# Second tail of a macaron block: each group's row gather waits for the expert products four groups ahead

**Trace summary.** One profiled execution on the slowest core, in us unless ns is written; L12 is line 12 of the kernel. 1 busy time (PEld: TensorE's weight loads), 2 busy tenths in 40 slices (PEclk: granted clock), 3 DMA queues, 4 the chain that ended last, 5 costly groups with the idle time before them and its releaser, 6 DMA issues. The chain is left out here.

```text
span 2553.6 us, 44413 instructions
## 1 busy us (share of the span) xinstructions
PE 2207.6 (86%) x15218; PEld 1319.4 (52%) x15220; DVE 1953.6 (77%) x5108; ACT 1521.2 (60%) x3101; POOL 963.1 (38%) x1045
## 2 busy tenths in 40 slices
PE   6999997986499689999999999999997999994770
PEld 4666665875255334444444444444384666663660
DVE  4777776579598688898889898888564777777692
ACT  3444442456144359999999999999912444441561
POOL 2677663477344500000000000000023667763576
PEclk8999998999799879999999999999998999997895
DMA  3332251672355645654445555555063222121452
GB/s 105 100 105 79 70 182 58 223 241 89 111 169 169 158 91 104 110 102 95 97 103 104 109 100 96 100 102 107 20 206 99 67 75 75 53 80 58 131 172 92
DMA packets 244671, 281.43 MB, mean 110 GB/s; under 512 B 41808, under 2 KB 212880, under 8 KB 243808
## 3 DMA queue, kind: packets, MB, share of 16 engines
q1 hardware_dynamic: 217712, 218.02, 34.5%
q0 software_dynamic: 16384, 50.35, 6.1%
q10 hardware_dynamic: 10352, 10.23, 1.4%
HBM read 190.63 MB, written 94.16 MB: 112 GB/s over the span
## 5 line engine op out<-in xcount | busy, mean ns | idle before, releaser
L2160 DVE CUSTOM_DVE_ANT_0 banks<-banks,attn_bias 128x128 f32<-128x128 f32 (+7 forms) x1024 | 759.7, 778 | 110.2 <-PE banks L1867 84.0
L2073 ACT ACTIVATE attn_probT<-banks 128x512 f32<-128x512 f32 x1152 | 623.4, 623 | 61.6 <-PE banks L1884 51.3
L1867 PE MATMUL banks<-attn_kst,attn_qst 96*128 96x512 bf16 (+3 forms) x1536 | 421.6, 336 | 22.8 <-DMA attn_qst<-qparts 13.1
L1884 PE MATMUL banks<-attn_qst,attn_kst 99*128 99x256 bf16 (+3 forms) x2176 | 412.0, 281 | 15.6 <-ACT attn_probT L2073 7.1
L2218 POOL CAST attn_lowp<-attn_lowT 128x32 bf16<-128x32 f32 x64 | 13.5, 211 | 851.4 <-DVE attn_lowT L2168 851.4
L1906 PE MATMUL banks<-attn_probT,attn_vb 128*32 128x256 f32 (+3 forms) x4352 | 315.8, 400 | 8.2 <-ACT attn_probT L2073 7.6
L1884 PEld LDWEIGHTS banks<-attn_qst,attn_kst 99*128 99x128 bf16 x2176 | 187.0, 98 | 170.6 <-ACT attn_probT L2073 55.6
L420 PE MATMUL banks<-ffn_xT,winT 128*128 128x512 f32 x512 | 246.8, 605 | 4.6 <-DVE ffn_w L689 1.7
L1867 PEld LDWEIGHTS banks<-attn_kst,attn_qst 96*128 96x128 bf16 x1536 | 117.6, 97 | 255.1 <-DVE attn_low L2160 157.5
L2061 ACT COPY banks<-attn_biasT 128x512 f32<-128x512 f32 x384 | 228.4, 630 | 28.6 <-DMA attn_biasT<-neardT 22.0
L836 POOL TENSOR_TENSOR ffn_xs<-ffn_xs,own 128x512 f32<-128x512 f32 x128 | 134.4, 1060 | 252.9 <-DVE ffn_xs L677 149.4
(11 more groups left out here) (252 smaller groups left out, 4065.9 us busy)
## 6 DMA issues: line engine op xcount, KB each, us to landing
rows<-ffn_xs SPq DMA_DIRECT2D x64, 512.0 KB, 4.7
attn_qst<-qparts SPq DMA_DIRECT2D x384, 64.0 KB, 3.0
attn_kst<-kparts SPq DMA_DIRECT2D x186, 128.0 KB, 5.2
ffn_xs<-in_L_ffn_w_dram SPq DMA_DIRECT2D x16, 1024.0 KB, 12.1
attn_biasT<-neardT SPq DMA_DIRECT2D x128, 128.0 KB, 5.4
attn_bias<-neard SPq DMA_DIRECT2D x128, 128.0 KB, 2.2
qparts<-qkv_part SPq DMA_DIRECT2D x32, 384.0 KB, 2.8
kparts<-qkv_part SPq DMA_DIRECT2D x32, 384.0 KB, 2.8
```

Source lines behind the costliest of these rows:

```text
L1867: mm = nc.tensor.matmul(score[k % 2][:, a:e], qst[0:K6, u, half, hh, ii * P:(ii + 1) * P], kst[0:K6, u, hh, a:e], start=True, stop=True)
L1884: mm = nc.tensor.matmul(tbank[t % 3][:, at:at + nb * P], kst[:, u, hh, j * P:(j + 1) * P], qst[:, u, half, hh, x:x + nb * P], start=(k == ...
L2073: nc.scalar.activation(probT[:, g % 2, i, 0:w], tbank[t % 3][:, 0:w], ACT.Exp, scale=-1.0).then_inc(s_exp, 1)
L2160: nc.vector.tensor_tensor_reduce(out=part, in0=part, in1=bias[:, hh, T - w:T], scale=1.0, scalar=BIG, op0=ALU.add, op1=ALU.min, accum_out= ...
```

**Timings so far.**

- Time, median of 3 runs: 2553.77 us (2550.66 to 2554.94)
- The profiled execution: 2555.29 us, span 2553.6 us
- Busy in the span: PE, DVE, ACT, POOL: 86%, 77%, 60%, 38%
- POOL on the chain that ended last, from 2200 us on: gathers (L1047), scatters (L1065): 17.2%, 17.3%
- Gather of one tile, from issue to landing, median: 3.8 us
- 2403 to 2464 us: DVE busy, POOL busy, DMA share: 58.3 of 61 us, 46.5 of 61 us, 0.72

**Task.**

```python
y1 = _ln(x + _mha(x, ...)) * ln1_g + ln1_b
gates = jax.nn.softmax(y1 @ wg, axis=-1)
idx = jnp.argmax(gates, axis=-1)                 # expert of each row
loc = ...                                        # place of the row in its expert
keep = loc < cap
h = jnp.einsum('ecd,edf->ecf', disp, w1) + b1[:, None, :]
y = jnp.einsum('ecf,efd->ecd', h, w2) + b2[:, None, :]
out = jnp.where(keep[:, None], gate_val[:, None] * y[...], 0.0)
y2 = _ln(y1 + out) * ln2_g + ln2_b
```

**Patch.** In the second tail GpSimd waits, ahead of the gathers of each group from the fifth on (n = 4), until the products of group n - 4 are done.

```diff
                 if turn == 0 and n >= 12:
                     pool.wait_ge(s_w12ps, n - 7)
                     pool.wait_ge(s_acc, n - 7)
+                if turn and n >= 4:
+                    pool.wait_ge(s_zps, 2 * (n - 3))
                 gather(n)
             for n in range(NG):
                 pool.wait_ge(s_fin, n + 1)
```

**Estimate beforehand.** The prediction took GpSimd's issuing to bound the second tail. The last group's gathers would start at 2466.75 instead of 2459.48, so 2553.8 + 7.3 = 2561.1 us; expected 2561 us, range 2558 to 2565 us.

**Outcome.** Change in run time: +0.28%.

The changed kernel takes 2560.59 us (median of 29 runs, 2553.32 to 2566.68) against 2553.58 us before (median of 30 runs, 2547.69 to 2558.88): 7.0 us more, a ratio of 1.0028 with a 95% interval of 1.0022 to 1.0034.

The account below looks back on a forecast made before the run.

Parts of the forecast that it names:

- GpSimd's issuing bounds the tail, so a delay goes to the end in full: Second tail: GpSimd issues 64 gathers, then 64 scatters without a break; any last-gather delay reaches the end in full.
- The gathers go at 5.0 us a group, the products at 6.3, so only the last hold counts: Second tail: products set the pace, waits don't add up; sixteenth group's gathers held from 2459.48 until 2465.90, 6.4 us later.
- The products are not held back: Second tail: the last group's rows would land at about 2474.5, ahead of its transposes' start at 2478.50.
- A restart behind another engine costs GpSimd 0.85 us: GpSimd's start after waiting for another engine: 0.85 us, taken from cast to first gather, 0.3 us of it the usual gap.
- Faster products once gathers are spread out: Second tail: products at 5.8 us a group instead of 6.3, twelfth done 2.5 us earlier, time 2558.5 us; same: 0.18.

**Why the prediction was right.**

**The main cause.** The change makes the kernel 7.0 us slower (2560.59 against 2553.58 us, ratio 1.0028, 1.0022 to 1.0034) because it holds GpSimd's last four gathers until the twelfth group's products are done, and GpSimd's row of gathers and scatters is what ends the kernel. Counted from the first gather of the second tail, the last group's gathers start at 83.77 us in place of 76.40, and the last scatter at 169.11 us in place of 162.03.

**"GpSimd's issuing bounds the tail, so a delay goes to the end in full": right.** The 7.37 us of delay at the last group became 7.08 us at the last scatter. With the last group's wait alone, 6.0 us there became 5.75 us. No scatter waited for the rows that it stores: after the change VectorE's last addition ended at 2503.61 us, and the last group's scatters began at 2546.96 us, 43 us later. The view of the chain that ended last must not be taken as further evidence. On the page of the changed kernel its shares are

```profile
PE 14%; DVE 5%; POOL 2%; issue 2%; ACT 1%; DMA 0%; DVEq 0%; POOLq 0%; ACTq 0%
```

where POOL had 5% before and DVE 3%. The chain leaves GpSimd for VectorE at one scatter:

```profile
2485.79 0.97 POOL L1067 DMA_INDIRECT out_dram<-ffn_xs,ffn_inv  x1 [0.30 <-DVE ffn_xs L1449]
```

This is the first scatter of the fourth group. By the program it waits for VectorE's fourth addition, which ended at 2434.95 us; the one named ended at 2485.78 us by chance and is the twelfth. The 0.30 us ahead is the gap that every scatter has, so nothing was waited for here, and the path through VectorE ahead of it is no path of this kernel. TensorE's products did hold the gathers, as the starts above show; the shares don't show it.

**"The gathers go at 5.0 us a group, the products at 6.3, so only the last hold counts": right.** The products' pace wins from the tenth group on: its first gather was held for 0.4 us, and the last group's gathers were 7.37 us late. With eleven of the twelve waits taken out and only the last group's left, the kernel still took 2559.52 us (ratio 1.0023, 1.0014 to 1.0033). With eleven waits that look five groups back instead of four it took 2554.71 us (1.0002, 0.9993 to 1.001). So neither the number of waits nor the instruction costs anything that these runs can measure; the time at which the last of them is met does. And most of the gap of pace is VectorE's: without its multiplication by the gain the products went at 5.32 us a group in place of 6.30, no wait held, and the changed kernel was 0.6 us behind the unchanged one with the same work left out (167.00 against 166.37 us from first gather to last scatter, one trace each). What sets the 5.32 us stays open.

**"The products are not held back": right, with less to spare than it seems.** They took 31.53 us for five groups, 31.52 before. But with the wait set three groups back the kernel took 2577.1 us, 23.6 us more (1.0083), and not the 13.7 us that one more group of hold gives by itself: TensorE turns group n + 1 over before it multiplies group n, so gathers and products then wait for each other in a loop. TensorE's mean granted clock was 0.85 of full speed there from 2405 to 2440 us, against 1.00, so the lower clock may have a part in the difference beside the loop; no run parts them.

**"A restart behind another engine costs GpSimd 0.85 us": mis-sized.** It was read from the first gather after the index table. Behind TensorE's products the gather began 0.28 us after their modelled end. The term was 0.57 us too large; it was made up by products that ended 0.67 us later against the first gather in the profiled run (83.49 against 82.82 us). The products were late from the first group on: the first group's, behind two idle stretches of 4.6 and 3.6 us, took 5.66 us at a mean granted clock of 0.64 of full speed (a mix of the two levels, 1.2 and 2.4 GHz), in the profile of before, behind 4.6 and 3.2 us, 4.70 us at 0.77, and with the last wait alone 4.25 us at 0.85. Each is one execution, and the end of the twelfth group's products varies with it: 83.49, 82.82 and 82.16 us. Behind the hold, GpSimd's row to the last scatter was 0.29 us shorter than before (85.34 against 85.63 us). So 7.3 us in the prediction against 7.0 measured is partly luck.

**"Faster products once gathers are spread out": did not happen.** The DMA share fell from 0.73 to 0.62 (2420 to 2455 us), and the products' pace stayed at 6.30 us: VectorE was busy for 34.1 of these 35 us after the change and 34.0 before.

**What to carry to other kernels.**

Where one engine issues an unbroken row of transfers to the end, a wait put into that row costs at best nothing. Several waits don't add up: for each, compare the time at which the row reaches it by itself with the time at which it is met; the one that is latest sets the price, and here that was the last. How far back such a wait looks is paid in groups at the slower side's pace (four back cost 7.0 us, five back nothing that could be measured). When it comes closer than the distance by which the consumer works ahead, producer and consumer wait for each other in turn, and the price is more than one group's pace higher (three back cost 23.6 us where 13.7 were expected). Six long gathers with 0.9 us each looked like a cost here and were none, since they fell inside holds: with all earlier waits taken out, 5.75 of the 7.08 us stayed.

**What the runs showed of the hardware.**

A gather or scatter of GpSimd that began 0.1 us or more into one of VectorE's 128x1024 operations, whose two operands are both in SBUF, was held until that operation ended. It then ended 0.81 us or a little more after VectorE's operation: in the changed kernel the gather from 2459.14 us, 0.18 us into the addition below, took 1.87 us; in the runs without the multiplication one that began 0.10 us into it took 1.95 us and one at 0.49 us took 1.55 us. Those that began with it or up to 0.04 us into it were not held, and then VectorE's operation took 1.25 to 1.29 us in place of 1.22. Those that began 0.2 us ahead of it took 0.94 to 1.05 us, near their usual time, and VectorE's operation took its usual 1.22 or 1.23 us. GpSimd's gather and VectorE's addition in the changed kernel:

```profile
2459.14 1.87 POOL L1047 DMA_INDIRECT ffn_xs<-rows,ffn_inv  x1 [0.70 <-PE banks L1280]
```

```profile
2458.96 1.22 DVE L1449 TENSOR_TENSOR ffn_xs<-ffn_xs 128x1024 f32<-128x1024 f32 x1
```

When both 128x1024 operations were left out, no gather or scatter was held, though VectorE's other operations ran on. The kernel before is nearly free of this by a coincidence of pace: five gathers take 6.3 us, as long as one group of VectorE, so the two keep step. From 2420 to 2460 us two gathers of each five began 0.2 us ahead of the multiplication or the addition, one in the last 0.2 us of the addition and two outside both. Only one gather, at 2414.47 us, was held to 1.87 us, and one scatter took 1.12 us. Left without the multiplication, VectorE's round fell to 5.3 us, the two slid against each other, and the kernel got slower by 0.2% (2557.47 against 2551.68 us) with less work. Its nine long gathers and scatters took 5.6 us more than as many of the usual 0.95 and 0.97 us, the two long ones of the kernel before 1.1 us; the tail grew by 4.3 us. The Trainium skill's page "SBUF — State Buffer", section "SBUF: two separate sides", says that VectorE and GpSimd share a pair of ports under an exclusive lock, which an operation of VectorE with two SBUF inputs also takes against a GpSimd operation that reads SBUF. The traces here agree where VectorE's operation began first: the gathers read their indices from SBUF, and 1.22 us of VectorE's operation delayed them by up to 1.0 us. They show no such hold the other way: an operation of VectorE that began during a gather or scatter ran beside it and took at most 0.07 us longer.
